# The third tap of two heads moves from a far tile to VectorE

## The edit

`far` holds six heads in place of eight. For the last two heads of each half VectorE adds the third tap to `near`, reading the shifted keys from `kpad`; the instruction stands behind the middle taps of these heads and a drain, and the signal that `near` is ready moves to it. GpSimd no longer makes its second far tap. The far product has 6 x 64 = 384 columns, added to the first 384 of the 512 that the near product has written. The copy of new keys into `kpad` also waits for VectorE's taps.

```diff
-        far = [tile(f"far{h}", [P, NB, HH, S]) for h in range(2)]
+        FAR = HH - 2
+        far = [tile(f"far{h}", [P, NB, FAR, S]) for h in range(2)]
...
                 if w is not None:
                     shift_top(w[1], w[2], 0)
-                if c is not None:
-                    far_tap(c[0], 1 - p, h, 6)
...
-                    pe.wait_ge(far_pool, 2 * n + 2)
+                    pe.wait_ge(far_pool, n + 1)
...
-                for m, keys in enumerate((near, far)):
+                for m, (keys, columns) in enumerate(((near, HH * S), (far, FAR * S))):
                     for b in range(BT):
-                        last = nc.tensor.matmul(ps_s[s][64 * b:64 * b + 64, :],
+                        last = nc.tensor.matmul(ps_s[s][64 * b:64 * b + 64, 0:columns],
                                                 qT[p][:, (BT * s + b) * S:(BT * s + b + 1) * S],
                                                 keys[half][:, BT * s + b, :, :], start=(m == 0), stop=(m == 1))
...
-                need(act, far_pool, 4 * c - 4)
+                need(act, far_pool, 2 * c - 2)
+                need(act, near_done, 2 * c - 2)
...
-                last = nc.vector.scalar_tensor_tensor(
+                nc.vector.scalar_tensor_tensor(
                     out=near[half][:, :, j, :], in0=ps_k, scalar=consts["cw"][:, o, 1:2],
                     in1=near[half][:, :, j, :], op0=ALU.mult, op1=ALU.add)
-                if j == HH - 1:
-                    last.then_inc(near_done, 1)
+
+            def last_taps(p, half, n):
+                dve.drain()
+                for j in (FAR, FAR + 1):
+                    o = HH * half + j
+                    last = nc.vector.scalar_tensor_tensor(
+                        out=near[half][:, :, j, :], in0=kpad[p][:, :, 2:S + 2], scalar=consts["cw"][:, o, 2:3],
+                        in1=near[half][:, :, j, :], op0=ALU.mult, op1=ALU.add)
+                last.then_inc(near_done, 1)
...
                 middle(6, 7)
+                if k is not None:
+                    last_taps(1 - p, h, k[2])
                 if h == 0 and y is not None:
                     layernorm_stats(y)
```

## The program it belongs to

```python
scores = jnp.einsum('bhqd,bhkd->bhqk', Q, K) / np.sqrt(dh).astype(np.float32)
x = scores.transpose(0, 2, 1, 3).reshape(b * s, h, s)
x = lax.conv_general_dilated(x, conv_w, window_strides=(1,), padding=[(KS // 2, KS // 2)],
                             dimension_numbers=('NCW', 'OIW', 'NCW'))
x = x + conv_b[None, :, None]
scores = x.reshape(b, s, h, s).transpose(0, 2, 1, 3)
weights = jax.nn.softmax(scores, axis=-1)
out = jnp.einsum('bhqk,bhkd->bqhd', weights, V).reshape(b, s, e)
```

## Baseline

| what | value |
|---|---|
| median of 3 runs | 1277.85 us |
| profiled execution's own time | 1278.51 us |
| its span in the profile | 1276.8 us |
| TensorE matmul busy | 1069.5 us (84%) |
| VectorE busy | 813.0 us (64%) |
| ScalarE busy | 697.3 us (55%) |
| GpSimd busy | 642.6 us (50%) |
| near products (L305) | 512 matmuls of 512 columns, 137.8 us |
| far products (L305) | 512 matmuls of 512 columns, 132.6 us |
| middle taps on VectorE (L538) | 256, 177.3 us, 743 ns each |
| far taps on GpSimd (L197) | 64, 122.6 us, 1916 ns each |

### One profiled run, no edit

One profiled execution on the slowest core, in us unless ns is written; L12 is line 12 of the kernel. 1 busy time (PEld: TensorE's weight loads), 2 busy tenths in 40 slices (PEclk: granted clock), 3 DMA queues, 4 the chain that ended last, 5 costly groups with the idle time before them and its releaser, 6 DMA issues. The chain is left out here.

```text
span 1276.8 us, 29453 instructions
## 1 busy us (share of the span) xinstructions
PE 1069.5 (84%) x9255; PEld 769.2 (60%) x9255; DVE 813.0 (64%) x2193; ACT 697.3 (55%) x1271; POOL 642.6 (50%) x833
## 2 busy tenths in 40 slices
PE   3899999999999999676566542079999999999977
PEld 1355555555555555454343322079999999999933
DVE  1778778777777787166555554256666656566648
ACT  1778888888888885443333321045555555555500
POOL 1756666666666664015555555424444444444434
PEclk9899999999999999596768765589999999999989
DMA  2101010101101000111111111111111111111157
GB/s 69 34 10 34 10 34 8 33 11 38 33 8 33 0 1 2 33 34 59 51 50 42 34 34 34 46 47 49 48 46 47 47 44 48 44 49 44 39 169 230
DMA packets 76950, 55.09 MB, mean 43 GB/s; under 512 B 11206, under 2 KB 71760, under 8 KB 76896
## 3 DMA queue, kind: packets, MB, share of 16 engines
q1 hardware_dynamic: 56704, 33.13, 9.3%
q0 software_dynamic: 8416, 16.93, 4.0%
q10 hardware_dynamic: 11776, 4.36, 1.3%
HBM read 32.68 MB, written 22.16 MB: 43 GB/s over the span
## 5 line engine op out<-in xcount | busy, mean ns | idle before, releaser
L538 DVE SCALAR_TENSOR_TENSOR near<-ps,c_cw,near 128x512 f32<-128x512 f32 x256 | 177.3, 743 | 33.4 <-ACT near L444 32.8
L1478 DVE TENSOR_TENSOR f_hidden<-ps,f_silu 128x512 f32<-128x512 f32 x135 | 93.4, 692 | 128.2 <-ACT f_silu L1453 111.9
L857 POOL DMA_INDIRECT rows<-row,to x128 | 124.0, 969 | 59.0 <-issue 58.4
L1385 POOL DMA_INDIRECT results<-f_y,f_place x135 | 134.8, 998 | 33.7 <-POOL f_gate L1383 20.0
L1409 PE MATMUL ps<-f_xT,f_w 128*128 128x128 f32 x1080 | 143.7, 276 | 0.0
L1414 PE MATMUL ps<-f_xT,f_w 128*128 128x128 f32 x1080 | 143.5, 276 | 0.0
L1423 PE MATMUL ps<-f_w,f_hidden 128*128 128x128 f32 x1080 | 142.7, 275 | 0.0
L305 PE MATMUL ps<-near,qT 128*64 128x512 f32 x512 | 137.8, 616 | 5.8 <-POOL far L197 5.8
L197 POOL TENSOR_TENSOR near<-kpad,c_cw 128x1024 f32<-128x1024 f32 x64 | 121.4, 1917 | 38.7 <-ACT kpad L425 38.7
L1448 ACT COPY f_w<-w_all 128x512 f32 x135 | 83.6, 619 | 98.7 <-PE ps L1423 97.0
L305 PE MATMUL ps<-far,qT 128*64 128x512 f32 x512 | 132.6, 596 | 0.0
(11 more groups left out here) (200 smaller groups left out, 1857.3 us busy)
## 6 DMA issues: line engine op xcount, KB each, us to landing
f_row<-rows SPq DMA_DIRECT2D x135, 65.0 KB, 1.8
c_parts<-results SPq DMA_DIRECT2D x16, 512.0 KB, 4.6
staged<-in_L_ffn_w SPq DMA_DIRECT2D x24, 256.0 KB, 4.2
x_in<-in_x SPq DMA_DIRECT2D x16, 256.0 KB, 2.9
ctx_in<-in_ctx SPq DMA_DIRECT2D x16, 256.0 KB, 2.9
out<-c_done ACTq DMA_DIRECT2D x16, 256.0 KB, 3.8
results<-f_y,f_place POOLq DMA_INDIRECT x135, 2.3
rows<-row,to POOLq DMA_INDIRECT x128, 2.3
```

Source lines behind the costliest of these rows:

```text
L538: last = nc.vector.scalar_tensor_tensor(out=near[half][:, :, j, :], in0=ps_k, scalar=consts["cw"][:, o, 1:2], in1=near[half][:, :, j, :], ...
L857: pool.indirect_dma_start(rows, bass.IndirectOffsetOnAxis(to[p][:, t, n:n + 1], 0), row[p][:, t, n, :], None).then_inc(scattered, 16)
L1385: pool.indirect_dma_start(results, bass.IndirectOffsetOnAxis(place[s][:, 0:1], 0), y[s][:], None, bounds_check=last_place, oob_is_err=Fals ...
L1478: nc.vector.tensor_tensor(hidden[p][:], ps_3[p], silu[p][:], ALU.mult).then_inc(hidden_done, 1)
```

## A guess before measuring

The prediction took TensorE to bound self-attention: 27 us saved by shorter far products, less about 12 us returned through late normalisation, leaves 15 us, giving 1263 us, range 1251 to 1273.

## On the chip

The edit hardly moved the run time (+0.25%).

The changed kernel took 1281.51 us, the median of 7 runs (1280.79 to 1283.41), against 1278.05 us before in the same comparison: ratio 1.0025, 95% interval 1.0015 to 1.0035. It is about 3.5 us slower where 15 us of gain were forecast.

What follows compares the result with a forecast made beforehand.

Steps and rivals of the forecast that it cites:

- TensorE sets the pace, and the shorter far product saves it 27 us: Self-attention, 40 to 480 us: TensorE busy 439.29 of 440.00 us; cutting far matmuls to 384 columns saves 27 us, 0.85 an item.
- the forecast's 14.8: Self-attention stage: each of 32 items takes about 14.8 us, from 120 middle taps, eight an item, in 220 us.
- The new taps cost 1.5 us an item, and VectorE ends close to full: VectorE, two added taps per item: 1.5 us, 1.6 with the drain, 51 us in all, nearly filling its idle time.
- the forecast left 0.55 us (3 less 2.45): VectorE per item: about 3 us idle, of which the extra taps and TensorE's 0.85 us saving take 2.45.
- The way named to the slower side: All-SBUF taps near 1 us beside GpSimd; VectorE limits, stalling TensorE 2 us a pair: 1283 us; slower by over 0.2%: 0.09.
- The taps fit in the step without the statistics and not in the one with them: VectorE before its second row maximum: 2.20 us wait without layer-norm statistics holds the taps; 0.29 us with them makes it late.
- Behind the late maximum stands the normalisation, and then the value products, which wait 0.5 to 1 us in each pair of items: of 27 us 12 return: Normalisation to TensorE's value products: 1.87 us slack, broken by 0.5 to 1 us a pair; about 12 us lost, 15 stay.
- the forecast 2.5: Delay, near 2.5 us, expected to exceed the 1.87 us between the normalisation's end and TensorE's value products.
- GpSimd isn't the limit: GpSimd in self-attention: busy 288.95 of 440.00 us; losing one 1.9 us tap per item was not counted as limiting.

## Afterwards

### Why the prediction was wrong

The main cause: in the step with the layer-norm statistics VectorE's two new taps delay the second subtraction of the row maxima. ScalarE works in a fixed order, so its exponential comes late, and so do two of its own first taps and the value copy behind it (the copy of the value products out of PSUM), for which TensorE waits. TensorE had 0.4 us of waits for that copy from 40 to 480 us before the change and 18.1 us with it. With the value copy put ahead of those two taps, and the change otherwise whole, the kernel took 1264.89 us where the change took 1281.51; the same exchange without the change gave 1277.38 against 1278.31 us, nothing.

Point by point:

- *TensorE sets the pace, and the shorter far product saves it 27 us.* Right: the far products went from 132.6 to 105.2 us. What can be had of it in this kernel is less. With the shorter product and no new taps the kernel took 1259.92 us against 1278.85, 19 us less, as TensorE then meets ScalarE's value copy in the step after the key product (5.1 us of waits). That limit stood right below TensorE before. The waits of the matmuls hardly show it in the kernel before (0.4 us); those of the weight loads ahead of the same products do, 4.2 us in 24 places from 40 to 480 us. (An item took 14.89 us, four of them 59.56; the forecast's 14.8 comes from 220 us over 15 items, which are 14.7. Nothing hangs on it.)
- *The new taps cost 1.5 us an item, and VectorE ends close to full.* The cost is right: 749 ns a tap. VectorE didn't end close to full: 383.45 of 440 us busy leave it 1.9 us an item, where the forecast left 0.55 us (3 less 2.45). The way named to the slower side, taps slowed down beside GpSimd until VectorE is the limit, isn't how the kernel became slower: only the first two new taps were slow, 1757 and 2414 ns, in the pipeline's start (below).
- *The taps fit in the step without the statistics and not in the one with them.* Right, and shown: with the taps in the first step alone the kernel took 1271.93 us, in the second alone 1286.43 us, against 1278.85.
- *Behind the late maximum stands the normalisation, and then the value products, which wait 0.5 to 1 us in each pair of items: of 27 us 12 return.* This is the step that failed, in the link and in the size. The normalisation ended 0.44 us ahead of the value products: its lead of 1.87 us had shrunk by 1.43 us and not by the forecast 2.5, and TensorE didn't wait for it. (With the value copy put ahead of the two first taps that wait did come up, at 4.9 us from 40 to 480 us.) The second way out of the same late maximum was not followed: GpSimd's shift, VectorE's second subtraction, ScalarE's exponential, the value copy. The forecast read TensorE's slack at one of VectorE's consumers, and the shorter slack was at the other, behind two more engines. From the first maximum to the end of the second subtraction VectorE took 12.18 us where it had taken 10.56 in the same turn before. With ScalarE's 4.1 us and TensorE's 13.74 us behind them they close a loop of 30.1 us, as long as before (30.15). Four items took 59.56 us before and after: the loop gave back all of the 3.4 us by which TensorE had become shorter.
- *GpSimd isn't the limit.* By load, yes: 231.74 of 440 us. By order, no: its layer-norm operations start when the statistics are ready, which the taps delay, and then stand ahead of the shift for the late maximum, 0.5 us each time. VectorE waited 7.3 us for that shift from 40 to 480 us, and 1.4 us before the change. With the layer-norm operations moved one step later the change took 1272.09 us.
- *Nothing was said of the pipeline's start.* The taps of the first item overlap with no other work of TensorE and stand in front of TensorE's first score product. It started at 42.36 us and not at 39.14. Of these 3.2 us, 0.4 had come before the first key product; from that product to the first score product it took 13.24 us in place of 10.39. The first item's taps make this difference of 2.85 us: with taps only in the step without the statistics, so that the first item has none, it was 10.39 us again, and with taps only in the other step 13.24. The start, and not the steady stretch, is why self-attention came out longer and not merely the same: the kernel was 3.26 us late by 156 us, and 1.74 us at the last normalisation (520.24 against 518.50 us). The two profiled executions end 2.5 us apart, and the measured difference is 2 to 4.5 us by the interval: what comes behind the last normalisation is unexplained.

On the order of ScalarE's work the Trainium skill, in "PSUM — Partial Sum Buffer", section "Engine vs sequencer instructions", says "ScalarE/VectorE/GpSimdE queues are strict FIFO." The trace agrees: in one turn of the changed kernel two first taps, whose input lay ready since before the step's first pair of taps at 307.44 us, started at 312.37, behind an exponential that had waited 1.50 us.

### What to carry to other kernels

When work moves onto an engine with idle time, look at the very step into which it goes: with 2.2 us of spare time in one step and 0.29 us in the other, the same instructions gave 1271.93 us in the first and 1286.43 us in the second. Follow every consumer of what becomes late, over all engines and through their fixed orders, until the chain closes on itself; the sum of that loop, against the bottleneck's new and shorter time, is the forecast. If the change still stalls, put the operation for which the bottleneck waits ahead of others in the late engine's queue, and count the start of the pipeline by itself.

### What the runs showed of the hardware

A tap on VectorE with both tensor inputs in SBUF can be held up by GpSimd. Durations of all new taps in the kernel after (shortest, median, longest in ns, first and last start), and of the middle taps, which read one input from PSUM:

```profile
L539 DVE SCALAR_TENSOR_TENSOR near<-ps,c_cw,near x256: 735/743/752, 32.7 to 495.1; 128x512 f32<-128x512 f32 x128
L547 DVE SCALAR_TENSOR_TENSOR near<-kpad,c_cw,near x64: 743/750/2414, 38.2 to 496.6; 128x512 f32<-128x512 f32 x64
```

The long ones are the first two, 1757 and 2414 ns, 4.09 us together, when GpSimd made first and far taps. Its own instructions became longer as well, as GpSimd's timeline of the kernel after shows:

```profile
31.84 3.79 POOL L199 TENSOR_TENSOR near<-kpad,c_cw 128x1024 f32<-128x1024 f32 x2 [11.68 <-ACT kpad L426]
35.58 1.94 POOL L199 TENSOR_TENSOR far<-kpad,c_cw 128x1024 f32<-128x1024 f32 x1
37.47 4.24 POOL L199 TENSOR_TENSOR near<-kpad,c_cw 128x1024 f32<-128x1024 f32 x2
41.67 2.38 POOL L199 TENSOR_TENSOR far<-kpad,c_cw 128x1024 f32<-128x1024 f32 x1
```

The eight middle taps of the first item, from 32.73 to 38.09 us, ran beside the first of these rows at 740 to 751 ns. In a turn of the steady stretch the new taps fall into a time without GpSimd taps (303.32 us; the far tap had run from 297.86 to 299.79), and cost 0.75 us, although ScalarE's far taps read the same keys beside them (from 303.84 us). The Trainium skill, in "SBUF — State Buffer", section "Who interferes with whom", says: "A DVE instruction with two SBUF inputs contends with a GpSimd instruction that reads SBUF", and that one with at most one SBUF input outside the 2-port modes doesn't. The trace agrees with both: 1757 and 2414 ns against 743 to 753 for the other 62 new taps, which start from 53 us on, and at most 752 for the middle taps. About 2.7 us of the longer start (4.09 less the 1.41 us of two taps in the steady stretch) are this. The kernel with taps only in the step without the statistics, which has none in its first item, has no long tap (742 to 752 ns) and not the longer start; no run kept the first item's taps and took only GpSimd away from beside them.
